# Regional attention with a convolution: the first projection place of a body moves from behind the attend of the pair ahead to between the scores and that attend

## The diff under test

In each body from the second on, the first place is filled right after the scores, where before it was filled after the attend and the transposes of the reciprocals. The tables of pieces and marks are new throughout; the stream of pieces keeps its order. Two entries of the table for the middle images are shown here of 25.

```diff
 NEXT_IMAGES = (
-    "3171 .1WW ....", "1404 .2.4 ....", ...
+    "3162 .1WW ....", "2223 .2.4 ....", ...
 )
...
             for h, slots in BODIES[1:]:
                 scores(h)
+                if is_duo(h):
+                    fill(h, 0)
                 if is_duo(h - 1):
                     for slot in BODIES[h - 1][1]:
                         image_read(slot)
                     attend(h - 1)
                     turn_recips(h - 1)
                 for i, slot in enumerate(slots):
-                    fill(h, 2 * i)
+                    if i or not is_duo(h):
+                        fill(h, 2 * i)
                     if is_duo(h):
                         turn_probs(h, 2 * i)
                     image_part(slot)
                     fill(h, 2 * i + 1)
                     if is_duo(h):
                         turn_probs(h, 2 * i + 1)
```

More of the change, by code:

```diff
@@ L171 @@
 FIRST_IMAGE = (
[5 rows of a table removed]
[5 rows of a table added]
 )
 NEXT_IMAGES = (
[5 rows of a table removed]
[5 rows of a table added]
 )
 LAST_IMAGE = (
[L186 to L191, removed]
+    "2242 .3.. ..H.", "2131 .... H.W.", "1332 .... .HE.", "2202 W..5 ....", "2330 .... .II.",
+    "2231 .... .H.W", "2312 ...W .H..", "3230 .W.. ..E.", "2313 .... .N.E", "0440 .... .HE.",
+    "1232 .2.W ....", "2221 .... .W.W", "2312 .... .H.W", "2242 ..4. .H..", "2112 4... ...W",
+    "2312 .... .E.W", "2230 .... .W..", "2241 ..4W N...", "2240 .... .II.", "1322 .... .H.W",
+    "4110 .... N...", "3322 .... NH.H", "2222 .... .N.W", "2212 .... .W..", "14 .. NW", "0330 .... ..I.",
+    "000000040020 ............ .......N..N.",
 )
```

## The program it belongs to

```python
xn  = group_norm(x)                                  # 32 groups
q, k, v = split(xn @ qkv_w.T + qkv_b)                # 256 channels each, 8 heads of 32
idx = top_k(pool(q) @ pool(k), 4)                    # 49 regions per image
key_g, val_g = take(k, idx), take(v, idx)            # 256 keys for each region
attn = softmax((q * SCALE) @ key_g.T)
o = attn @ val_g + depthwise3x3(v) + lepe_b
out = x + o @ out_w.T + out_b
```

## Baseline

| | |
|---|---|
| time, median of 3 (lowest, highest) | 1755.62 us (1755.33, 1763.09) |
| the profiled execution: time, span | 1761.2 us, 1759.1 us |
| granted TensorE clock | 0.997 |
| TensorE matmuls busy | 1643.8 us, 93% |
| TensorE weight loads busy | 1374.0 us, 78% |
| VectorE busy | 1532.4 us, 87% |
| ScalarE busy | 1380.3 us, 78% |
| GpSimd busy | 1064.4 us, 61% |
| chain that ended last, TensorE's share | 71% |

### Its profile

The page is one execution under the profiler, slowest core; times in us unless marked ns, Lnnn a source line. Parts: engine busy times, 40 slices in busy tenths (PEclk is TensorE's granted clock), DMA queues, the critical chain, the costliest instruction groups (busy, mean ns, idle before and its releaser), DMA issues.

```text
span 1759.1 us, 73643 instructions
## 1 busy us (share of the span) xinstructions
PE 1643.8 (93%) x26568; PEld 1374.0 (78%) x26568; DVE 1532.4 (87%) x2951; ACT 1380.3 (78%) x4401; POOL 1064.4 (61%) x2548
## 2 busy tenths in 40 slices
PE   4999999999999999899999999999999999999897
PEld 4878887888778887788778887788787888777676
DVE  6589898999889999889898989899898888889895
ACT  2488887888888888788778888888887888877674
POOL 3256565666566665666566666666656666667654
PEclk9999999999999999999999999999999999999999
DMA  6233434353434343434344444434433333456555
GB/s 203 79 98 118 135 112 136 110 153 124 125 114 140 113 154 115 131 111 132 118 130 125 128 135 119 130 119 137 127 121 109 112 111 115 147 172 221 184 178 191
DMA packets 164632, 234.43 MB, mean 133 GB/s; under 512 B 19232, under 2 KB 146912, under 8 KB 164272
## 3 DMA queue, kind: packets, MB, share of 16 engines
q1 hardware_dynamic: 141408, 129.71, 25.1%
q0 software_dynamic: 22864, 100.02, 16.9%
HBM read 166.80 MB, written 62.85 MB: 131 GB/s over the span
## 4 chain that ended last, share of the span: by engine, by line
PE 71%; DVE 11%; ACT 6%; issue 6%; DMA 2%; SPq 2%; POOL 1%; POOLq 0%; DVEq 0%; ACTq 0%
PE chunk_bank L1144 22%; PE pt_bank L1260 13%; PE s_bank L1238 11%; PE o_bank L1278 8%; PE chunk_bank L1158 5%; DVE neg_max L976 5%; ACT probs L759 4%; PE o_bank L1260 4%; DVE lepe L863 3%; PE o_bank L1286 3%; PE chunk_bank L1186 2%; PE chunk_bank L1171 2%; DMA v_sel<-v_dram 1%; SPq L458 1%; ACT probs_t L769 1%
## 5 line engine op out<-in xcount | busy, mean ns | idle before, releaser
L759 ACT ACTIVATE probs<-s_bank,neg_max 128x256 f32<-128x256 f32 x1568 | 733.3, 482 | 232.4 <-DVE neg_max L976 232.4
L517 POOL COPY k_sel<-k_all 128x128 f32 x1568 | 403.4, 305 | 469.3 <-PE s_bank L1238 385.2
L863 DVE SCALAR_TENSOR_TENSOR lepe<-v_band,taps,lepe 128x448 f32<-128x448 f32 x896 | 621.6, 744 | 0.0
L976 DVE TENSOR_REDUCE neg_max<-s_bank 128x2 f32<-128x512 f32 x784 | 486.9, 683 | 130.0 <-PE s_bank L1238 129.0
L1144 PE MATMUL chunk_bank<-xn,wqkv 128*128 128x224 f32 x2544 | 577.6, 356 | 7.7 <-issue 4.9
L1144 PEld LDWEIGHTS chunk_bank<-xn,wqkv 128*128 128x128 f32 x2544 | 442.6, 191 | 9.5 <-issue 4.6
L769 ACT COPY probs_t<-pt_bank 128x512 f32<-128x512 f32 x611 | 366.0, 599 | 52.3 <-PE pt_bank L1260 51.3
L1260 PE MATMUL pt_bank<-ident,probs 128*128 128x128 f32 x2444 | 380.1, 278 | 28.5 <-ACT probs L759 16.0
L1260 PEld LDWEIGHTS pt_bank<-ident,probs 128*128 128x128 f32 x2444 | 276.6, 141 | 123.1 <-issue 71.6
L529 POOL TENSOR_TENSOR lepe<-o_norm,lepe 128x128 f32<-128x128 f32 x392 | 268.3, 704 | 147.9 <-DVE o_norm L999 144.5
L759 ACT ACTIVATION_READ_ACCUMULATOR probs<-s_bank,neg_max 128x1 f32 x1568 | 331.7, 212 | 0.0
(11 more groups left out here) (81 smaller groups left out, 1451.5 us busy)
## 6 DMA issues: line engine op xcount, KB each, us to landing
v_sel<-v_dram SPq DMA_DIRECT2D x1568, 64.0 KB
xn<-x_dram POOLq DMA_DIRECT2D x56, 448.0 KB, 4.6
v_dram<-v_stage SPq DMA_DIRECT2D x112, 224.0 KB
resid<-x_dram POOLq DMA_DIRECT2D x31, 448.0 KB, 4.3
out_dram<-resid POOLq DMA_DIRECT2D x31, 448.0 KB, 3.8
spill<-lepe POOLq DMA_DIRECT2D x25, 448.0 KB, 3.6
xn<-spill POOLq DMA_DIRECT2D x25, 448.0 KB, 6.0
resid<-x_dram POOLq DMA_DIRECT2D x25, 224.0 KB, 3.2
```

Of the source, the lines that this page charges most:

```text
L517: last = pool.tensor_copy(k_sel[:, r % K_SLOTS, :, RT * j:RT * (j + 1)], k_all[:, b % 2, :, bass.ds(reg[j] * RT, RT)])
L759: act.activation(probs[:, 2 * (j % 2) + i, :], s_bank[:, u, KEYS * at:KEYS * (at + 1)], ACT.Exp, bias=neg_max[:, h % 2, col:col + 1], accu ...
L863: ins = dve.scalar_tensor_tensor(row, v_band[:, n % BANDS, k, t // 3:t // 3 + RS, t % 3:t % 3 + W], taps[:, k, t:t + 1], row, ALU.mult, AL ...
L976: dve.tensor_reduce(neg_max[:, h % 2, 2 * j:2 * j + 2], scored, AX.X, ALU.max, negate=True).then_inc(max_done, 1)
```

## Timing with the edit

New time over old: 0.9954, so close to no change.

The changed kernel took 1746.62 us (median of 20 runs, 1741.9 to 1755.61) against 1755.47 us for the kernel before (20 runs). The ratio is 0.9954, 95% interval 0.9939 to 0.9969: about 8 us faster. Single executions of one kernel spread over some 14 us, and the profiled ones are at the upper end here (1755.36 us after, 1761.2 us before). So the ratios decide, and the profiles only tell where time lies.

The account below looks back on a forecast made before the run. The prediction took TensorE to bound the steady part; an 18 us gain from shorter waits against 18 us of tile-shape changes came near nothing, and +3 us with the new table gave 1758 us, range 1738 to 1780 us in 8 cases of 10.

Parts of the forecast that it names:

- TensorE bounds the steady part: Steady bodies: about 8 us each, matmuls nearly without gaps, TensorE busy 1643.8 of 1759.1 us; ScalarE's exponentials come next.
- Cost: one more change of tile shape in each body, 0.09 us, 18 us in all: New order in each body: one added tile-shape change, 199 x 0.09 = 18 us, less where TensorE would await an exponential anyway.
- Gain: waits at the attend and at the transposes of the reciprocals, 18 us: Attend and reciprocal transposes get 0.5 to 0.9 us more time, saving 12 + 6 = 18 us of their waits.
- The new table may shift it by some microseconds: Tables of pieces: the new one was allowed some microseconds on a near-zero sum, entered as +3 us.
- The sum, +3 us, 1758 us: Whole kernel: gain and cost near nothing, with +3 us for the new table, giving a forecast of 1758 us.

## Looking back

### Why the prediction was wrong

**The main cause of the measured gain is the tables of the first and the last image (the end tables), not the move.** The changed kernel's ratio is 0.9954. The old order with only the new tables for the first and last image took 1748.0 us, ratio 0.9961 (0.9944 to 0.9979). The changed kernel with only these two tables put back took 1756.6 us, ratio 1.0011 (0.9991 to 1.0031). In the profiles the six middle images, three quarters of all bodies, last 1240.1 us before and 1240.1 us after; the first image goes from 207.5 to 205.1 us and the last with the tail from 216.3 to 211.4 us, together 7.3 of the span's 7.5 us. A stretch of one execution is known to some 3 us only, as kernels with the same program in it differ by so much. But over the eight kernels profiled the last image with the tail takes 214.1 to 216.5 us with the old table and 208.5 to 211.4 us with the new one; the first takes 207.5 to 209.1 us with the old and 205.0 to 207.9 us with the new.

**The move itself nets out near nothing, and by the old tables it costs.** The new order with all old tables took 1764.6 us, ratio 1.0047 (1.0030 to 1.0064). With the new tables for the end images and the old one for the middle, the old order has 0.9961 and the new order 0.9966: no difference that can be measured. With all new tables the ratios are 0.9973 and 0.9954, with intervals that overlap. The order and the tables act on each other: the end tables are worth 0.0039 of the time in the old order and 0.0081 in the new one with the old middle table.

Step by step:

- *TensorE bounds the steady part.* That held: 93% busy before, 96% after, and its share of the chain of waits rose from 71% to 79%.
- *Cost: one more change of tile shape in each body, 0.09 us, 18 us in all.* The mechanism was right, the size was not. A projection of four matmul records gives way to the attend (probabilities times values) after 0.96 us and to a transpose after 0.76 us, so this border between shapes costs 0.20 us; behind a projection of two records it cost nothing that shows. The other new border, scores to projection, is free: the projection follows the scores after 1.05 us, as the attend did. Over the run TensorE's busy time for the same matmuls rises by 26.9 us with the order alone and by 29.0 us with order and tables, but by 1.6 us with the tables alone. I had read the price from the border between a transpose and the scores, which is another pair of shapes.
- *Gain: waits at the attend and at the transposes of the reciprocals, 18 us.* The size was about right. All the waits at these two groups of matmuls went from 37.8 us (19.8 + 6.7 + 4.6 + 4.5 + 2.2) to 17.1 us (13.0 + 4.1), 21 us less. The reason I gave was wrong for the greater part. I took the attend's issue waits for reads of image constants by VectorE, but they can stand inside an attend, where no such read is. The timeline before, and the DMA packets from 746 to 747.5 us:

```profile
745.21 1.12 PE L1238 MATMUL s_bank<-k_sel,q_all 32*64 32x256 f32 x32
746.26 0.98 PE L1278 MATMUL o_bank<-probs_t,v_sel 128*32 128x64 f32 x55
749.41 0.33 PE L1278 MATMUL o_bank<-probs_t,v_sel 128*32 128x64 f32 x9 [2.17 <-issue]
```

```profile
q1 hardware_dynamic: 374, 0.36, 78.9%
q0 software_dynamic: 8, 0.03, 4.1%
q8 instruction: 1, 0.02, 4.0%
```

  After 55 of 64 matmuls TensorE stands for 2.17 us, although the only semaphores inside an attend are waited for ahead of each region, at 0 and at 32. A packet of instructions moves just before. I read this as TensorE running out of instructions: scores and attend are 96 small matmuls, with a weight load each, in some 2 us. The whole trace bears this out. The other ten, 3.2 us in all, lie elsewhere and may be the reads I had in mind. The chunk between scores and attend gives the supply about 0.96 us more. The attend's issue waits fell to 13.0 us after and to 9.8 us with the order alone. The issue waits of all TensorE's matmuls are 33.6 us before, 26.8 with the tables alone, 13.9 after and 11.7 with the order alone. No run changed the instruction supply by itself, so the place and the time of the waits are shown, and the late packet as their cause is read from them. The packets ahead of such waits took no longer than the others (1.02 us, median).
- *"The new table may shift it by some microseconds."* This is the step that failed. In the new order the tables are worth 1764.6 - 1746.6 = 18 us, in the old one 1755.5 - 1751.1 = 4 us, and the two end tables alone in the old order about 7 us. I had costed the move in detail and the tables not at all, though the diff replaced every entry but one, and the first and last image have tables of their own.
- *The sum, +3 us, 1758 us.* The time measured, 1746.6 us, lies in the range of 1738 to 1780 us, but on the other side of zero. For the order alone the sum (18 - 18, then +3) erred the other way: it took 9 us more than before, not 3. TensorE's busy time rose by 27 us where 18 were reckoned, and the exponentials kept TensorE waiting as long as before (16.0 and 17.7 us), where I had let that hide a part of the cost. That the time fell inside the range at all is luck: two misses of opposite sign.

What in the end tables does it is seen in part. In the first image the transposes of the values wait for VectorE to take an output chunk out of their bank wherever the old table is used. These are the waits of TensorE from 84 to 290 us, first in the kernel before, then with the new order and old end tables, then after:

```profile
PE chunk_bank L1186 <- DVE resid L961: 2.1, 2, 1.4
```

```profile
PE chunk_bank L1186 <- DVE resid L961: 3.1, 4, 1.2
```

```profile
PE chunk_bank L1186 <- DVE resid L961: 0.3, 1, 0.3
```

The other kernels with the new first table have 0.3 us there as well, and the order alone with the old one has 3.1. So this wait is about 2 to 3 us of the first image. It is part of the first image's 4 us under the new order (209.1 us with the old table, 205.0 and 205.1 with the new). In the old order it doesn't settle the time by itself: with all new tables the first image lasted 207.9 us, with 3.8 us of issue waits at the attend. In the last image no such single wait stands out. Which entries there matter, and whether it is the counts of pieces or the marks, was not tried.

Two things stay open. The middle table matters with the order in a way that the profiles do not resolve: it brought the new order from 0.9966 to 0.9954, and with old end tables from 1.0047 to 1.0011, yet the profiled middle images differ by about 1 us in the new order, less than the spread of single executions. And in the old order all three new tables (0.9973) came out no better than the two end tables alone (0.9961); the intervals overlap. The new middle table alone in the old order was not run.

### What to carry to other kernels

When a change moves work and remakes a schedule for it, cross the two: the move with the old schedule and the schedule with the old order. Here that took the gain away from the move that names the change. Give parts of a schedule that run once, for the first and last image, a price of their own; 50 of 200 bodies held the gain. And read the price of a border from the very pair of tile shapes that will meet (0.20 us here, not 0.09), because TensorE's busy time rising for the same matmuls (here by 29 us) can eat what its idle time gives back.

### What the runs showed of the hardware

Instructions reach TensorE in blocks. The page of the kernel before has them as a queue of its own:

```profile
q8 instruction: 214, 3.51, 0.8%
```

That is 3.51 MB / 214 = 16.4 KB for each packet, and 2 x 26568 matmuls and weight loads / 214 = 248 instructions, about one block for each body of 8 us. The packets are felt at a fixed place. Of the kernel's 37 issue waits before, 25, with 29.3 of 33.6 us, stand at place 193 or 194 of a block of 256 of TensorE's records, and each ends 2.2 to 3.1 us after a packet of this queue started. After the change it is 20 of 21 waits, with 13.2 of 13.9 us. I read this as waits where a block's arrival meets the burst of scores and attend; they cluster (for example, ended at 739, 749, 856, 866, 990 and 999 us before). The page Advanced Engine Details and Errata of the Trainium skill says under "ISA Cache" that a line of the instruction cache is 16 KB, 256 instructions; the packets agree with that. No semaphore shows these waits, and the profile calls them issue.
